# Attention outputs kept as channels by queries, and a first stage with the normalising on ScalarE and one routing pass

### What does this kernel compute?

```python
# x: (2, 2048, 256) f32; 16 heads of 16 channels; 8 experts
xn = _layernorm(x)
qkv = (xn @ w_qkv + b_qkv)                  # split into q, k, v per head
q, k = apply_rope(q), apply_rope(k)
w = softmax(einsum('bhqd,bhkd->bhqk', q, k / 4))
attn = einsum('bhqk,bhkd->bhqd', w, v) -> (B, L, 256) @ w_out + b_out
idx = argmax(einsum('bsd,td->bst', xn, sign(tile_sigs)))     # one expert per token
ffn = xn @ W[idx] + b[idx]
out = x + attn + ffn
```

### Which lines change?

Stage A: `x` is normalised by ScalarE (scale `rstd`, bias `-mean * rstd`) instead of VectorE; the gate scores of all 32 tiles are kept, and `route` runs once, after the last group, on whole arrays. Columns 16 to 31 of `vh` are all ones, so that 16 rows of `o_ps` per group hold the sums. Stage B: the score matmuls read the queries in another order, so that each row block of `o_ps` holds 512 consecutive queries; `o_acc` has two buffers, and SyncE moves each slot's 16 channels by four DMAs into `o_t` (channels by queries) and the sums by four DMAs into `den`. VectorE takes the reciprocal of `den` in key tile 3, SyncE spreads it through DRAM to 16 partitions of `rden_t`, and GpSimd multiplies `o_t` by it once per 8 heads. The transposes of `o_acc` and their wide bank are gone. SyncE's and GpSimd's programs of stage B are written out instead of looped. Stage C multiplies `o_t` by `w_out` directly, with no gather, transposes or copies; the last group of heads is normalised by GpSimd inside stage C, after the adds of the first 8 tiles.

```diff
+            def normalise_x(i, s):
+                act.wait_ge(mean_done, G + 1)
...
+                for t in range(GT):
+                    last = nc.scalar.activation(xn_sb[g][:, t, :], x_sb[g][:, t, :], ACT.Identity, bias=mean_part[:, t:t + 1],
+                                                scale=rstd[:, t:t + 1])
+                last.then_inc(xn_done, 1)
...
-                for t in range(GT):
-                    last = nc.vector.tensor_scalar(xn_sb[g][:, t, :], x_sb[g][:, t, :], moments[:, t, 0:1],
-                                                   rstd[:, t:t + 1], ALU.subtract, ALU.mult)
-                last.then_inc(xn_done, 1)
+                nc.vector.scalar_tensor_tensor(mean_part[:], moments[:, :, 0], -1.0, rstd[:], ALU.mult, ALU.mult).then_inc(mean_done, 1)
...
-            def route(i, s):
...
+            def route():
+
+                ranks = rank_row[:].unsqueeze(1).broadcast_to([P, TILES, T])
+                dve.wait_ge(v_done, TILES + 2)
                 nc.vector.tensor_reduce(gmax[:], gate[:], AX_X, ALU.max).then_inc(gate_step, 1)
...
+                nc.vector.tensor_tensor(highest[:], gate[:], gmax[:].unsqueeze(2).broadcast_to([P, TILES, T]),
+                                        ALU.is_equal).then_inc(gate_step, 1)
...
-                if s % MB == 1 and exists(i, s - MB):
-                    route(i, s - MB)
...
             bodies(dve, step)
+            route()
...
+def take_rden(dve, nc, slot, u, den, rden, o_moved, rden_done, rden_out):
...
+    dve.wait_ge(o_moved[a], 16 * MOVES * ((slot - u) // 2 + u // 2 + 1) if isinstance(slot, int) else
+                (slot - u) * (8 * MOVES) + 16 * MOVES * (u // 2 + 1))
...
+    nc.vector.reciprocal(rden[a][:], den[a][:]).then_inc(rden_done, 1)
+
+
+def move_o(sp, slot, o_acc, o_t, den, o_moved):
+
+    a, first, g = slot % 2, slot % GROUP_HEADS * DH, slot // GROUP_HEADS
+    for c in range(QC):
+        sp.dma_start(o_t[first:first + DH, g, c * 512:(c + 1) * 512], o_acc[a][VW * c:VW * c + DH, :]).then_inc(o_moved[a], 16)
+        sp.dma_start(den[a][VW * c:VW * (c + 1), :],
+                     o_acc[a][VW * c + DH:VW * c + DH + 1, :].rearrange("a (p n) -> a p n", p=VW)).then_inc(o_moved[a], 16)
+
+
+def spread_rden(sp, slot, rden, rden_t, rden_dram, rden_done, rden_out, rden_in, normed):
...
+    sp.dma_start(rden_dram[slot].rearrange("(p n) -> p n", p=P), rden[slot % 2][:]).then_inc(rden_out, 16)
+    sp.wait_ge(rden_out, 16 * (slot + 1))
...
+    sp.dma_start(rden_t[first:first + DH, :], rden_dram[slot].partition_broadcast(DH)).then_inc(rden_in, 16)
+
+
+def normalise(pool, nc, g, o_t, rden_t, o_moved, rden_in, normed):
...
+    for c in range(QC):
+        last = nc.gpsimd.tensor_tensor(o_t[:, g, c * 512:(c + 1) * 512], o_t[:, g, c * 512:(c + 1) * 512],
+                                       rden_t[:, c * 512:(c + 1) * 512], ALU.mult)
+    last.then_inc(normed, 1)
...
-    O_AT = 2
+    O_AT = 3
...
+            for slot in range(1, SLOTS):
+                sp.wait_ge(o_read, slot)
+                move_o(sp, slot - 1, o_acc, o_t, den, o_moved)
+                if slot + HEAD_BUFS - 1 < SLOTS:
+                    load_slot(slot + HEAD_BUFS - 1)
+                i, u = divmod(slot - 1, HEAD_BUFS)
+                for c in ffn_tiles(slot - 1, i, u):
+                    store_ffn(i - 1, c)
+                spread_rden(sp, slot - 1, rden, rden_t, rden_dram, rden_done, rden_out, rden_in, normed)
+                if slot + 1 < SLOTS:
+                    load_shift(slot + 1, (slot + 1) % HEAD_BUFS)
...
-            def turn_o(slot, k):
-
-                pe.wait_ge(o_read, slot + 1)
-                for c in range(KT // QC):
-                    mm = nc.tensor.transpose(wide_ps[k % WIDE][:, c * P:(c + 1) * P], o_acc[:, c * P:(c + 1) * P], ident_sb[:])
-                mm.then_inc(wide_mm, 1)
...
+            for n in range(TILES):
+                if n == TURN:
+                    normalise(pool, nc, LAST // GROUP_HEADS, o_t, rden_t, o_moved, rden_in, normed)
+                pool.wait_ge(x_in[n % TURN], 16 * (n // TURN + 1))
+                nc.gpsimd.tensor_tensor(x_sb[n % TURN][:], x_sb[n % TURN][:], bout_row[:], ALU.add).then_inc(xb_done, 1)
...
+                if n == KT:
+                    pe.wait_ge(normed, SLOTS // GROUP_HEADS)
...
-                    last = nc.tensor.matmul(y_ps[c % BUFS][:, 0:D], ot_sb[c % BUFS][:, k * P:(k + 1) * P], wout_sb[:, k, :],
+                    last = nc.tensor.matmul(y_ps[n % BUFS][:, 0:D], o_t[:, b * KD + k, t * P:(t + 1) * P], wout_sb[:, k, :],
                                             start=(k == 0), stop=(k == KD - 1))
```

More of the change, by code:

```diff
@@ L64 @@
 SCORE_BITS = 24
+GROUP_HEADS = P // DH
+MOVES = 2 * (L // 512)
 LOG_P = P.bit_length() - 1
@@ L140, in routed_attention_kernel @@
         ffn_sb = v_sb
-        o_sb = keep("o_sb", [P, KT, SLOTS * DH])
-        stage_b(nc, ffn_w, ffn_b, parts_dram, fold_dram, xn_dram, id_dram, y_dram, v_sb, ffn_sb, o_sb, onehot, ident_sb, ident_h,
+        o_t = keep("o_t", [P, SLOTS // GROUP_HEADS, L])
+        rden_t = keep("rden_t", [P, L])
+        o_acc = [keep(f"o_acc{i}", [P, 512]) for i in range(2)]
+        den = [keep(f"den{i}", [P, L // P]) for i in range(2)]
+        rden = [keep(f"rden{i}", [P, L // P]) for i in range(2)]
+        o_moved = [top.enter_context(nc.semaphore(f"o_moved{i}")) for i in range(2)]
+        rden_done = top.enter_context(nc.semaphore("rden_done"))
+        rden_out = top.enter_context(nc.semaphore("rden_out"))
+        rden_in = top.enter_context(nc.semaphore("rden_in"))
+        normed = top.enter_context(nc.semaphore("normed"))
+        stage_b(nc, ffn_w, ffn_b, parts_dram, fold_dram, xn_dram, id_dram, y_dram, v_sb, ffn_sb, o_t, rden_t, o_acc, den, rden,
+                o_moved, rden_done, rden_out, rden_in, normed, rden_dram, onehot, ident_sb, ident_h,
                 dispatch_sb, id_sb, q_st, k_st, f_st, stack_in, vh, shift, ones, before, chunk_max, exp_scale)
-        stage_c(nc, x, out, o_sb, ffn_sb, ident_sb, wout_sb, bout_row)
+        stage_c(nc, x, out, o_t, rden_t, o_acc, den, rden, o_moved, rden_done, rden_out, rden_in, normed, rden_dram,
+                ffn_sb, wout_sb, bout_row)
 def folded(qt):
@@ L160, in load_stacks @@
                 sp.dma_start(f_st[to, :], fold_dram[ka, bass.ds(row, DH), b]).then_inc(signal, 16)
+def take_rden(dve, nc, slot, u, den, rden, o_moved, rden_done, rden_out):
+    a = u % 2
+    dve.wait_ge(o_moved[a], 16 * MOVES * ((slot - u) // 2 + u // 2 + 1) if isinstance(slot, int) else
+                (slot - u) * (8 * MOVES) + 16 * MOVES * (u // 2 + 1))
+    if not (isinstance(slot, int) and slot < 2):
+        dve.wait_ge(rden_out, slot * 16 - 16)
+    nc.vector.reciprocal(rden[a][:], den[a][:]).then_inc(rden_done, 1)
[6 more added lines that the diff above has]
+def spread_rden(sp, slot, rden, rden_t, rden_dram, rden_done, rden_out, rden_in, normed):
+    first = slot % GROUP_HEADS * DH
+    sp.wait_ge(rden_done, slot + 1)
+    sp.dma_start(rden_dram[slot].rearrange("(p n) -> p n", p=P), rden[slot % 2][:]).then_inc(rden_out, 16)
+    sp.wait_ge(rden_out, 16 * (slot + 1))
+    if slot:
+        sp.wait_ge(rden_in, 16 * slot)
+    if slot >= GROUP_HEADS:
+        sp.wait_ge(normed, slot // GROUP_HEADS)
+    sp.dma_start(rden_t[first:first + DH, :], rden_dram[slot].partition_broadcast(DH)).then_inc(rden_in, 16)
+def normalise(pool, nc, g, o_t, rden_t, o_moved, rden_in, normed):
+    pool.wait_ge(rden_in, 16 * GROUP_HEADS * (g + 1))
+    for a in range(2):
+        pool.wait_ge(o_moved[a], 16 * MOVES * GROUP_HEADS // 2 * (g + 1))
+    for c in range(QC):
+        last = nc.gpsimd.tensor_tensor(o_t[:, g, c * 512:(c + 1) * 512], o_t[:, g, c * 512:(c + 1) * 512],
+                                       rden_t[:, c * 512:(c + 1) * 512], ALU.mult)
+    last.then_inc(normed, 1)
 def stage_a(nc, x, w_qkv, b_qkv, w_out, b_out, sigs_t, bqk_cols, rope, ident, swap, rank, dispatch, token_id,
@@ L219, in stage_a @@
         rstd = sb("rstd", [P, GT])
[L220 to L223, removed]
+        mean_part = sb("mean_part", [P, GT])
+        gate = sb("gate", [P, TILES, T])
+        gmax = sb("gmax", [P, TILES])
+        highest = sb("highest", [P, TILES, T])
+        ranked = sb("ranked", [P, TILES, T])
+        first = sb("first", [P, TILES])
         qk_sb = [sb(f"qk_sb{i}", [P, GROUP]) for i in range(2)]
@@ L395, in std_dev @@
                 nc.scalar.activation(std[:], moments[:, :, 1], ACT.Sqrt, bias=eps_col[:]).then_inc(std_done, 1)
+            def normalise_x(i, s):
+                G, g = group(i, s), s // MB % 2
+                act.wait_ge(mean_done, G + 1)
+                if later(G, 2):
+                    act.wait_ge(xt_mm, G - 1)
+                    act.wait_ge(xn_out[g], (i + s // BODY) * 16)
+                for t in range(GT):
+                    last = nc.scalar.activation(xn_sb[g][:, t, :], x_sb[g][:, t, :], ACT.Identity, bias=mean_part[:, t:t + 1],
```

(158 more changed lines are left out.)

90 lines of the change are left out of this document (13 added, 77 removed).

### What did one profiled run look like?

One profiled execution on the slowest core, in us unless ns is written; L12 is line 12 of the kernel. 1 busy time (PEld: TensorE's weight loads), 2 busy tenths in 40 slices (PEclk: granted clock), 3 DMA queues, 4 the chain that ended last, 5 costly groups with the idle time before them and its releaser, 6 DMA issues. The chain is left out here.

```text
span 1606.8 us, 41101 instructions
## 1 busy us (share of the span) xinstructions
PE 1484.2 (92%) x13303; PEld 498.5 (31%) x13303; DVE 1315.7 (82%) x2882; ACT 1280.7 (80%) x1606; POOL 335.0 (21%) x445
## 2 busy tenths in 40 slices
PE   6787899999999899998999899989999999999999
PEld 4444312222322223222222222222222232223227
DVE  6898789899888788887888788878887888888606
ACT  3232229999989888997899788988898889989985
POOL 5566305420011001100110011001110011002506
PEclk9898759999999999999999999999999999999999
DMA  6333400221122112211221122111120122111206
GB/s 224 106 127 100 133 19 2 55 60 45 27 49 58 37 41 57 57 41 42 56 57 41 42 57 57 41 42 38 46 59 20 35 56 57 27 33 35 80 1 209
DMA packets 67647, 95.17 MB, mean 59 GB/s; under 512 B 17989, under 2 KB 52437, under 8 KB 67170
## 3 DMA queue, kind: packets, MB, share of 16 engines
q1 hardware_dynamic: 52384, 59.01, 13.8%
q0 software_dynamic: 10512, 29.44, 7.1%
q10 hardware_dynamic: 4530, 3.90, 0.8%
HBM read 67.74 MB, written 24.15 MB: 57 GB/s over the span
## 5 line engine op out<-in xcount | busy, mean ns | idle before, releaser
L1121 ACT ACTIVATE probs<-st_ps 128x1024 f32<-128x1024 f32 x1024 | 1019.4, 1036 | 44.8 <-PE st_ps L1362 31.4
L1148 DVE TENSOR_REDUCE chunk_max<-wide_ps 128x1 f32<-128x512 f32 x1276 | 849.5, 687 | 179.3 <-PE wide_ps L1349 172.2
L1377 PE MATMUL o_ps<-probs,vh 128*32 128x256 f32 x8192 | 661.0, 395 | 33.3 <-issue 18.2
L1362 PE MATMUL st_ps<-q_st,k_st 51*128 51x512 f16 x2048 | 641.4, 385 | 0.0
L1349 PE MATMUL wide_ps<-k_st,q_st 48*128 48x512 f16 x1276 | 467.4, 394 | 7.4 <-DVE chunk_max L1148 2.3
L1090 ACT ACTIVATE apart_abs<-wide_ps 128x512 f32<-128x512 f32 x384 | 232.2, 605 | 134.7 <-PE wide_ps L1349 111.1
L1349 PE MATMUL wide_ps<-f_st,q_st 48*128 48x512 f16 x768 | 302.0, 395 | 14.7 <-DVE chunk_max L1148 12.9
L1377 PEld LDWEIGHTS o_ps<-probs,vh 128*32 128x32 f32 x8192 | 162.0, 108 | 380.3 <-issue 312.9
L1154 DVE CUSTOM_DVE_ANT_0 fold_sum<-wide_ps,apart_abs 128x512 bf16<-128x512 f32 x384 | 261.2, 680 | 3.2 <-PE wide_ps L1349 3.2
L1349 PEld LDWEIGHTS wide_ps<-k_st,q_st 48*128 48x128 f16 x1276 | 116.2, 93 | 324.6 <-issue 196.9
L1028 POOL COPY vh<-v_sb 128x256 f32 (+1 forms) x32 | 12.5, 397 | 918.7 <-ACT o_acc L1107 915.5
(11 more groups left out here) (146 smaller groups left out, 936.1 us busy)
## 6 DMA issues: line engine op xcount, KB each, us to landing
q_st<-qk_parts SPq DMA_DIRECT2D x192, 64.0 KB
k_st<-qk_parts SPq DMA_DIRECT2D x192, 64.0 KB
qk_parts<-parts SPq DMA_DIRECT2D x16, 512.0 KB, 2.9
ffn_sorted<-y_tile SPq DMA_DIRECT2D x40, 128.0 KB, 4.2
xn<-xn_sb SPq DMA_DIRECT2D x8, 512.0 KB, 3.5
xc_sb<-in_L_attn_x_dram SPq DMA_DIRECT2D x32, 128.0 KB, 2.7
out_dram<-y_sb SPq DMA_DIRECT2D x32, 128.0 KB, 2.5
x_sb<-in_L_attn_x_dram ACTq DMA_DIRECT2D x6, 512.0 KB, 3.8
```

Of the source, the lines that this page charges most:

```text
L1121: nc.scalar.activation(probs[kt % P_BUFS][:, half * (L // 2):(half + 1) * (L // 2)], st_ps[half][:], ACT.Exp, scale=scale).then_inc(exp_do ...
L1148: nc.vector.tensor_reduce(maxima[:, qt, j:j + 1], wide_ps[k % WIDE][:], AX_X, ALU.max).then_inc(wide_read, 1)
L1362: mm = nc.tensor.matmul(st_ps[half][:, c * 512:(c + 1) * 512], k_st[u][HALF:HALF + RA, kt * P:(kt + 1) * P], q_st[u][HALF:HALF + RA, j * 5 ...
L1377: last = nc.tensor.matmul(o_ps[VW * c:VW * (c + 1), half * OQ:(half + 1) * OQ], vh[u][:, kt, :], probs[kt % P_BUFS][:, q:q + OQ], start=(k ...
```

### How long did it take before?

| quantity | value |
|---|---|
| time, median of 3 | 1610.61 us (1610.22 to 1611.57) |
| profiled execution | 1608.61 us, span 1606.8 us |
| PE busy | 1484.2 us (92%) |
| DVE busy | 1315.7 us (82%) |
| ACT busy | 1280.7 us (80%) |
| POOL busy | 335.0 us (21%) |
| DMA | 95.17 MB, mean 59 GB/s |
| mean granted clock | 0.962 |

### What was predicted before the run?

VectorE was taken as nearly full in the first stage, TensorE bounding it after the change; in attention ScalarE was already busy 89.8 of 100 us. Sum: 1610.6 - 30 - 20 - 2 = 1558.6 us; predicted 1558 us, range 1533 to 1584.

### What happened to the run time?

Change in run time: +2.4%.

The changed kernel took 1649.83 us (1646.0 to 1655.94) against 1611.09 us: slower, ratio 1.0243 with a 95% interval of 1.0204 to 1.0281. The profiled execution took 1646.49 us, span 1644.7 us.

The account below looks back on a forecast made before the run.

Parts of the forecast that it names:

- the first stage: Stage A, eight groups of 512 tokens: taking 61 us of work from VectorE ends TensorE's wait and gains 30 us.
- the failed step: Stage B: denominators by DMA, awaited one key tile later, and eight transfers ahead of feed-forward stores, taken as mostly hidden.
- the transposes: Attention, 31 slots: dropping four transposes, their wait and VectorE's multiplications gains 0.65 us per slot, 20 us.
- The other side: Attention: sums landing late stall VectorE's reciprocal and TensorE 2.5 us per slot, 78 us, giving 1636 us; chance of slower 0.05.
- The last stage: Stage C: dropping gather, transposes and copies gains 2 us, with GpSimd's last normalising ahead of tile 8's adds.

### Why was the prediction wrong?

The kernel was slower by 2.4%, 1649.83 against 1611.09 us; the forecast was 1558 us, 1533 to 1584 us, with a chance of 0.05 for slower.

**Main cause.** SyncE's single in-order list of DMA issues became too long at the start of each slot, and VectorE waits for two results of it. The change puts eight moves (0.63 us each, 5.0 us) ahead of the 15 loads (mostly 0.46 us each, 8.3 us in all in the slot shown) and these ahead of the feed-forward stores. VectorE waited 51.3 us for the moved sums and 28.6 us for the stores (5.8 us before) between 300 and 1500 us, and 12.5 us more in slot 1, where the moves also stand behind a load that waits for GpSimd. These waits, less the 6.2 us that stay in slot 1, are 86.2 us, and stage B from first to last copy was 89.7 us longer than in the kernel without them. With the same instructions and only the stores issued ahead of the loads the kernel took 1586.5 us; with the four moves of the sums also issued first, 1556.3 us; with the stores early and the reciprocal three key tiles later, which is the kernel without these waits, 1555.9 us. For the sums the landing had a share beside the issues: in the late slots of the changed kernel where GpSimd gathers nothing, the same eight issues left waits of 0.6 us at most.

**Right: the first stage.** The forecast was 30 us from relieving VectorE of the normalising and the repeated routing. The new first stage put alone into the kernel before gave 34.9 us (1575.84 against 1610.73 us). Where VectorE had kept TensorE waiting 37.2 us for `xn_sb`, ScalarE's normalising left 10.7 us. The granted clock over the stage rose from 0.90 (45 to 180 us) to 1.00 (45 to 144 us), a part of the gain that the prediction did not name.

**Right, but hidden by the failed step: the transposes.** The forecast was 20 us from dropping the four transposes of each slot and the wait for their bank. With the stores early and the reciprocal three key tiles later, stage B from first to last copy took 1264.4 us against 1285.2 us in the kernel with the new first stage alone, 20.8 us less, although 6.2 us of waiting in slot 1 were left. What the transposes, their wait and VectorE's multiplications each gave was not separated.

**The step that failed.** The prediction saw that the reciprocal now depends on a DMA and that eight transfers stand ahead of the stores, and took both "as mostly hidden", at nothing in the sum, without pricing the issues or the landing. The trace before had a price for an issue: SyncE's loads stood mostly 0.46 us apart there, and eight of those are 3.7 us ahead of anything behind them. From the end of the copy to VectorE's arrival at the reciprocal there were 7.0 us of slack (6.9 to 7.3 us in nearly all slots of the changed kernel); eight issues and the landing took 8.4 to 9.9 us in the slots from 300 to 1500 us that waited over 1 us. As for the stores, in a slot near 690 us of the kernel before, the store was issued at 696.44 us, 7.5 us after SyncE's first load; in a slot near 690 us of the changed kernel it came at 702.69 us, 13.4 us after the first move. Before the change the store had been waited for in 6 of the 40 tiles already, 1.2 us at most, so in those it had no slack at all. The Trainium skill, DMA: Bandwidth & Descriptors, section Why a DMA increments its semaphore by 16 and not by 1, gives 512 sequencer cycles to one DMA instruction on the generations before the faster path of a later chip. With the sequencer's 1.2 GHz, from the Trainium skill, TensorE: Matmul & The Clock Gate, section Wait — 56ns, not 53.3ns?, that is an estimate of 0.43 us. The trace agrees for the loads (mostly 0.42 us each) and shows 0.59 us for the moves out of `o_acc`.

**The other side.** The strongest way to a slower kernel was named as stalls for the sums of 2.5 us in each of 31 slots, 78 us. The stall was of that size (1.4 to 2.9 us in most slots), but it was given the chance of an exception, and the second wait, for the stores, weighed more: issuing the stores ahead of the loads alone brought 63 us (16 us of the waits for the sums went with it), putting the reciprocal three key tiles later alone 16 us, both 94 us. The two do not add up, because they lie in line on VectorE: with the first gone, VectorE waits longer at the second (61.8 us in place of 28.6 us, 4.5 to 6.4 us each), and behind one of 5.67 us TensorE's granted clock stood at 0.50 for 8 us.

**The last stage.** The forecast was 2 us less; measured from the last copy it was 1.1 us more. Gather, transposes and copies went, but VectorE's reciprocal stood first and came 7.0 us after the start of the last copy, eight issues being ahead of it, and GpSimd's four multiplications of `o_t` (5.3 us) held the adds behind tile 8. GpSimd was busy 31.5 of 45 us, against 23.4 of 37 us, and the granted clock was 0.90 against 1.00. That these ate the gain is read from the trace; no run took them away.

**Open.** In the changed kernel the sums landed 4.6 to 4.9 us after the last issue in slots near 600 and 700 us, and 1.2 us after it in the last slot. The loads behind and the gathers of GpSimd were both in flight in the former. In the slot whose copy ended at 1447.9 us loads followed but no gather ran, and the sums landed within 1.2 us, which points to the gathers; no run took them away.

### What carries over to other kernels?

A result that leaves an engine's memory by DMA and is waited for within the same slot has a deadline: price it as the number of issues ahead of it in its queue times the time of one, plus the landing under the traffic of that moment, and compare that with the slack from the trace. Put what is waited for soonest first in an in-order queue and the bulk loads, which are wanted slots later, last. After an edit that removes one wait, look at the next wait on the same engine before adding gains, and where the granted clock falls behind a wait, count that loss on top of the wait.

### What was not expected of the hardware?

- A wait of VectorE can cost more than its length. With only the reciprocal put three key tiles later, VectorE waited 5.67 us for a store, TensorE's granted clock was then 0.50 for 8 us, and the slot took 48.88 us against 40.55 us without the wait: 8.3 us. Over all slots stage B was 79.4 us longer for 61.8 us of such waits. In the changed kernel the clock fell as well (0.54 and 0.60), but there the sum of the waits, 86.2 us, nearly is the loss, 89.7 us.
- VectorE's addition `roped` (128x512 f32 out of SBUF) took 872 ns on average in the first stage before and 1166 ns after, its fastest execution 691 and 692 ns in both. GpSimd was busy 83 of 135 us (45 to 180 us) in the one and 87 of 99 us (45 to 144 us) in the other. Thus 9.4 us of the time taken from VectorE came back; the cause was not tested.
